# A routed mixture-of-experts block: first expert stage routed in five steps, 71 tiles per expert stage

**Profiler page.** How to read it: one execution, slowest core, us unless ns; L and a number is a source line. 1 busy time by engine, 2 the same in 40 slices (tenths; PEclk the granted TensorE clock), 3 DMA queues, 4 the chain that set the end, 5 groups by cost and what they waited for, 6 DMA issues and landing times.

```text
span 1642.4 us, 32650 instructions
## 1 busy us (share of the span) xinstructions
PE 1548.1 (94%) x10304; PEld 1422.8 (87%) x10304; DVE 1016.2 (62%) x3519; ACT 783.3 (48%) x2213; POOL 597.7 (36%) x896
## 2 busy tenths in 40 slices
PE   5489998999999999999999999999999999979995
PEld 5479997988998899899889988998998898868995
DVE  6766774665556556555656555565656556657776
ACT  1345555545444444444444444444444445435653
POOL 2776101322323332433233343324333321325466
PEclk9999999999999999999999999999999999979998
DMA  7294542000000000000000000000000001125477
GB/s 247 97 302 139 152 121 109 25 3 1 14 14 14 14 21 8 24 11 21 8 20 14 14 17 11 23 5 27 14 14 14 29 31 32 38 88 143 142 239 249
DMA packets 70878, 102.95 MB, mean 63 GB/s; under 512 B 9148, under 2 KB 58172, under 8 KB 70716
## 3 DMA queue, kind: packets, MB, share of 16 engines
q1 hardware_dynamic: 35580, 44.16, 9.1%
q0 software_dynamic: 12672, 34.69, 6.2%
q10 hardware_dynamic: 22464, 22.02, 4.0%
HBM read 58.56 MB, written 42.28 MB: 61 GB/s over the span
## 4 chain that ended last, share of the span: by engine, by line
PE 83%; DVE 7%; issue 4%; ACT 3%; DMA 2%; POOL 1%; ACTq 0%; SPq 0%; DVEq 0%; POOLq 0%
PE bank L480 18%; PE bank L481 18%; PE bank L482 18%; PE bank L645 6%; PE bank L663 6%; PE bank L652 5%; PE bank L644 3%; PE bank L664 3%; PE bank L530 2%; PE bank L560 2%; PE bank L503 1%; PE bank L493 1%; ACT area L900 1%; DVE wall_lo L991 1%; POOL area L1563 1%
## 5 line engine op out<-in xcount | busy, mean ns | idle before, releaser
L1563 POOL TENSOR_TENSOR area<-area,rsum 128x128 f32<-128x128 f32 (+1 forms) x512 | 248.6, 505 | 792.5 <-DVE rsum L1341 792.5
L762 ACT ACTIVATE area<-bank 128x512 f32<-128x512 f32 (+1 forms) x456 | 255.6, 562 | 391.7 <-PE bank L482 211.5
L480 PE MATMUL bank<-wall_hi,xhi 128*128 128x256 f32 (+2 forms) x1088 | 356.2, 327 | 10.3 <-DVE xlo L1214 9.8
L900 ACT ACTIVATE area<-area,nmax 128x128 f32<-128x128 f32 (+1 forms) x512 | 228.4, 447 | 259.0 <-DVE nmax L1335 258.7
L1347 DVE COPY area<-bank 128x384 f32<-128x384 f32 x256 | 142.5, 557 | 308.4 <-PE bank L652 307.5
L481 PE MATMUL bank<-wall_lo,xhi 128*128 128x256 f32 (+2 forms) x1088 | 321.8, 296 | 0.0
L482 PE MATMUL bank<-wall_hi,xlo 128*128 128x256 f32 (+2 forms) x1088 | 318.8, 293 | 0.0
L1335 DVE CUSTOM_DVE_ANT_0 area<-bank,causal 128x128 f32<-128x128 f32 (+1 forms) x512 | 162.7, 355 | 104.4 <-PE bank L645 99.3
L480 PEld LDWEIGHTS bank<-wall_hi,xhi 128*128 128x128 f32 (+1 forms) x1088 | 206.8, 190 | 16.8 <-issue 15.1
L480 PE MATMUL bank<-xhi,wall_hi 128*128 128x512 f32 x512 | 213.6, 417 | 2.5 <-DVE xlo L1318 2.5
L481 PEld LDWEIGHTS bank<-wall_lo,xhi 128*128 128x128 f32 (+1 forms) x1088 | 209.1, 192 | 0.2
(11 more groups left out here) (168 smaller groups left out, 2885.5 us busy)
## 6 DMA issues: line engine op xcount, KB each, us to landing
lo_plain<-ffn_w_dram SPq DMA_DIRECT2D x16, 608.0 KB, 7.7
lo_plain<-x_carry SPq DMA_DIRECT2D x72, 129.0 KB, 2.5
area<-x_slots SPq DMA_DIRECT2D x72, 128.0 KB
y_rows<-area ACTq DMA_DIRECT2D x36, 256.0 KB
hi_plain<-y_tokens ACTq DMA_DIRECT2D x12, 512.0 KB, 6.6
resid<-x_dram SPq DMA_DIRECT2D x8, 512.0 KB, 7.7
lo_plain<-qk_w_dram SPq DMA_DIRECT2D x8, 512.0 KB
out_dram<-resid ACTq DMA_DIRECT2D x8, 512.0 KB, 5.8
```

The lines of the kernel that those rows point to most:

```text
L480: mm(out_, a_hi, b_hi, start=start, stop=False, **kw)
L762: copy = lambda o, i: nc.scalar.activation(o, i, ACT.Copy)
L900: nc.scalar.activation(prob[b][:, cs], prob[b][:, cs], ACT.Exp, bias=nmax[:, b, i:i + 1], scale=-1.0, accum_out=psum_e[:, b, i:i + 1]).the ...
L1563: p.tensor_tensor(prob[b][:, cs], prob[b][:, cs], rsum[:, b, i:i + 1].to_broadcast([P, w]), ALU.mult).then_inc(norm_done, 1)
```

**Starting point.**

| what | value |
| --- | --- |
| time before, median of 3 (lowest to highest) | 1639.17 us (1638.95 to 1639.52) |
| the profiled execution's own time | 1644.57 us |
| its span in the profile | 1642.4 us |
| TensorE busy (share of the span) | 1548.1 us (94%) |
| VectorE busy | 1016.2 us (62%) |
| ScalarE busy | 783.3 us (48%) |
| GpSimd busy | 597.7 us (36%) |

**Reference program.**

```python
def ffn(x, gate_up, down, router_w):            # E = 8, H = 176, D = 256
    h = x.reshape(-1, D)                        # T = 4096 tokens
    probs = softmax(h @ router_w.T)
    vals, idx = top_k(probs, 2); vals = vals / vals.sum(-1)
    combine = zeros(T, E); combine[t, idx[t]] += vals[t]
    out = 0
    for e in range(E):
        gate, up = split(h @ gate_up[e].T, 2)
        out += combine[:, e, None] * (silu(gate) * up @ down[e].T)
    return out

x = x + 0.5 * ffn(layernorm(x), ...)
x = x + attention(layernorm(x), W_K, W_Q, W_V, W_O)   # causal, 16 heads of 128
x = x + 0.5 * ffn(layernorm(x), ...)
```

**Modification.** The 32 tiles in front of the first expert stage are routed in five steps of 4, 4, 8, 8 and 8 tiles instead of four of 8. Only the first three steps come before the expert tiles; the logits of the last two are copied aside, and their choice, ranks and slots run on VectorE between the expert tiles (`late_route`), as does the second phase of the list. The normalisation moves from VectorE to ScalarE (`norm_pair`, with a shift that GpSimd prepares). The list's first phase uses the counts after two and three steps and rounds its bound the other way, so that a tile is listed once it is filled. The zeroing of each expert's last rows is issued by ScalarE instead of SyncE, at tiles 15 to 22. Each of the two expert stages has 71 tiles in place of 72, the last of them stored by itself in the first stage.

```diff
 ALLT = G * TILES
-RB = 4
-RT = ALLT // RB
-RP = RT // 2
+SIZES = (4, 4, 8, 8, 8)
+RB = len(SIZES)
+RT = max(SIZES)
+FROM = tuple(sum(SIZES[:r]) for r in range(RB + 1))
+PAIRS = ALLT // 2
+PART_FROM = (0, 2, 3, RB + B * S // 512 - 1)
 HC = FH // 2
 
...
 SPARE = E * REGION
 UNROLL = 4
-MT = -(-((TOPK * B * S + E * (P - 1)) // P) // UNROLL) * UNROLL
+MT = TOPK * B * S // P + E - 1
+LISTED = -(-MT // UNROLL) * UNROLL
 FIRST = (24, 32)
 LEVELS = G + 1
 TO_TILE = 1.5 * 2 ** 23 * P
+RANKS_AT, GAPS_AT = (4, 8, 11), (3, 7, 11)
 FIRST_ADDS = (42, 43, 50, 51)
...
+NEED_LEVELS = (((range(2, 4),), (range(1, 6, 4),)),
                ((range(4, 8, 3),), (range(4, 7, 2), range(7, 9))))
 
 
...
         logits_done, route_step, gap_exp, rank_done = sem("logits_done"), sem("route_step"), sem("gap_exp"), sem("rank_done")
         s_zero, end_done = sem("s_zero"), sem("end_done")
-        s_scatter = [sem(f"s_scatter{i}") for i in range(3)]
+        shift_step, late_done = sem("shift_step"), sem("late_done")
+        s_scatter = [sem(f"s_scatter{i}") for i in range(len(PART_FROM))]
         list_step, s_list = sem("list_step"), sem("s_list")
         s_xin = [sem(f"s_xin{i}") for i in range(UNROLL)]
...
             def tile_list(f, ph):
 
                 sp.wait_ge(list_step, list_at(f, ph) + list_steps(f, ph))
-                i0, n = ph * FIRST[f], (FIRST[f], MT - FIRST[f])[ph]
+                i0, n = ph * FIRST[f], (FIRST[f], LISTED - FIRST[f])[ph]
                 for c, tab in enumerate((tab_row, tab_w)):
                     sp.dma_start(tab[0:1, i0:i0 + n], list_i[0:n, ph, c:c + 1]).then_inc(s_list, 16)
 
...
+                    if f == 0 and i == 8:
+                        sp.wait_ge(*scattered(3))
                     if i == FIRST[f]:
...
                         at += rows_of(i)
                     load_rows(f, i, at[i])
-                    zero_at = (4, 18)[f]
-                    if i == zero_at:
-                        sp.wait_ge(end_done, f + 1)
-                    if zero_at <= i < zero_at + E:
-                        zero_end(f, i - zero_at)
-                    if i == (16, 24)[f]:
+                    if f == 1 and i == 18:
+                        sp.wait_ge(end_done, 2)
+                    if f == 1 and 18 <= i < 18 + E:
+                        zero_end(i - 18)
+                    if i == (22, 24)[f]:
                         tile_list(f, 1)
                     if f == 0 and 6 <= i < 6 + 2 * QK_CHUNKS and i % 2 == 0:
                         load_qk(i // 2 - 3)
...
+            def late_route(i):
+
+                if i in (5, 13):
+                    ranks(3 + i // 8, RT, ln_ps)
 
...
+            def early_router(q):
+                r = max(r for r in range(RB) if FROM[r] <= 2 * q)
+                router(q, q % 2, banks[early_banks[r]], E * (2 * q - FROM[r]))
+
+            for q in range(PAIRS):
                 ln_transpose(q, xn_all[2 * q:2 * q + 2])
                 if q >= 1:
-                    router(q - 1, (q - 1) % 2, banks[(q - 1) // RP], 2 * E * ((q - 1) % RP))
-                if q > RP and q % RP == 1:
-                    ranks(q // RP - 1, RT, banks[q // RP - 1])
-            router(q, q % 2, banks[RB - 1], 2 * E * (RP - 1))
-            ranks(RB - 1, RT, banks[RB - 1])
+                    early_router(q - 1)
+                if q in RANKS_AT:
+                    r = RANKS_AT.index(q)
+                    ranks(r, SIZES[r], banks[early_banks[r]])
+            early_router(PAIRS - 1)
             ffn_tiles(0)
 
...
+            def zero_end(e):
+
+                act.wait_ge(end_done, 1)
+                end = act.value_load(tab_end[0:1, e:e + 1], min_val=0, max_val=E * REGION - P)
+                act.dma_start(x_slots[bass.ds(end, P), :].rearrange("p (a d) -> p a d", d=P), zeros).then_inc(s_zero, 16)
+
+            def norm_pair(q):
+
+                r = max(r for r in range(RB) if FROM[r] <= 2 * q)
+                act.wait_ge(rstd_done, r + 1)
+                act.wait_ge(s_x[q // 2], 16)
+                for t in (2 * q, 2 * q + 1):
+                    last = nc.scalar.activation(xn_all[t], rows(t // TILES, t % TILES * D, D), ACT.Identity, bias=shift_all[:, t:t + 1],
+                                                scale=rstd_all[:, t:t + 1])
+                last.then_inc(xn_done, 1)
+
+            def store_last():
+
+                act.wait_ge(y_done, MT)
+                act.dma_start(y_rows[(MT - 1) * P:MT * P, :], y_sb[(MT - 1) % UNROLL]).then_inc(s_y[(MT - 1) % UNROLL // 2], 16)
 
...
+                        gap(3 + i // 8, RT)
+                    if f == 0 and 15 <= i < 15 + E:
+                        zero_end(i - 15)
                     if f == 1:
...
+                result(f, MT - 2, (MT - 2) % UNROLL)
                 if f == 0:
-                    store(f, MT - 4, 0)
-                result(f, MT - 2, UNROLL - 2)
-                result(f, MT - 1, UNROLL - 1)
+                    store(f, MT - 3, (MT - 3) % UNROLL)
+                result(f, MT - 1, (MT - 1) % UNROLL)
                 if f == 0:
-                    store(f, MT - 2, 2)
+                    store_last()
                 else:
                     load_tokens(G - 1)
                     for g in range(len(OUT_AT), G):
...
 
             act.wait_ge(s_const, 16 * 5)
-            for q in range(RB * RP):
+            norm_pair(0)
+            norm_pair(1)
+            for q in range(PAIRS):
                 xnt_copy(q, q % 2, *([(logits_done, q - 1)] if q >= 2 else []))
-                if q > RP and q % RP == 1:
-                    gap(q // RP - 1, RT)
-                if q >= RB * RP - E + 1:
-                    split_ffn(0, (q - (RB * RP - E + 1),))
-            split_ffn(0, (E - 1,))
-            gap(RB - 1, RT)
+                if q + 2 < PAIRS:
+                    norm_pair(q + 2)
+                if q in GAPS_AT:
+                    gap(GAPS_AT.index(q), SIZES[GAPS_AT.index(q)])
+                if q >= PAIRS - E:
+                    split_ffn(0, (q - (PAIRS - E),))
             ffn_tiles(0)
 
...
                 for t in range(nt):
                     v.max(top[:, t, :], lg[:, t, :]).then_inc(route_step, 1)
+
+            def topk_i(r, nt):
+
+                at = route_at(r)
                 dve.wait_ge(route_step, at + 1 + nt)
                 passed()
                 for t in range(nt):
...
+                bound = -half if (f, ph) == (0, 0) else half
                 for i in range(2):
                     step(v.memset(pre[i][:, 0:32], 0.0))
...
                     m = len(part)
-                    step(v.scalar_tensor_tensor(out=upto[:, at:at + m, :], in0=ends[:, part.start:part.stop:part.step, :], scalar=half,
+                    step(v.scalar_tensor_tensor(out=upto[:, at:at + m, :], in0=ends[:, part.start:part.stop:part.step, :], scalar=bound,
                                                 in1=start.unsqueeze(1).to_broadcast([P, m, E]), op0=ALU.add, op1=ALU.subtract))
...
                     hidden(f, i, u)
                     if i >= 1:
                         hidden_lo(f, i - 1, (u - 1) % UNROLL)
-                    if f == 0 and i in (1, 3, 5):
-                        (list_need, list_prefix, list_out)[i // 2](0, 1)
-                    if f == 0 and i == 8:
+                    if f == 0:
+                        late_route(i)
+                    if f == 0 and i == 20:
                         rows_find(0, 0)
-                    if f == 0 and i == 9:
+                    if f == 0 and i == 21:
                         rows_out(0, 0)
                     if f == 0 and i in FIRST_ADDS:
...
                             topk_b(r, TILES, (a - 1) * TILES)
                         if h == 11:
...
                 if a + 2 < G:
                     rows_out(0, a + 2)
 
-            def batch_stats(r):
-                ln_stats(r * RP, RT, r * RT // TILES, (stat_step, 4 * r * RP) if r else None, r * RT)
-
-            def batch_norm(r):
-                ln_norm(r * RP, r, RP, r * RT // TILES, xn_all[r * RT:(r + 1) * RT], at=r * RT)
-
-            def batch_route(r):
-                topk_a(r, RT, banks[r])
-                topk_b(r, RT, r * RT)
-                slots_out(r, RT, r * RT, banks[r])
+            def early_stats(r):
+                ln_stats(FROM[r] // 2, SIZES[r], FROM[r] // TILES, (stat_step, 2 * FROM[r]) if r else None, FROM[r])
+
+            def early_choice(r):
+                topk_a(r, SIZES[r], banks[early_banks[r]])
+                topk_i(r, SIZES[r])
+                topk_b(r, SIZES[r], FROM[r])
+
+            def early_slots(r):
+                slots_out(r, SIZES[r], FROM[r], banks[early_banks[r]])
+
+            def keep_logits(i):
+
+                dve.wait_ge(logits_done, FROM[4 + i] // 2)
+                passed()
+                v.tensor_copy(late_lg[i], banks[early_banks[3 + i]][:, 0:RT * E]).then_inc(late_done, 1)
+
+            def late_route(i):
+
+                r = 3 + i // 8
+                if i in (0, 8):
```

(142 more changed lines are left out.)

**After the run.** About level: a run takes 0.47% less time than it did.

| | before | after |
| --- | --- | --- |
| time, median (lowest to highest) | 1639.17 us (1637.18 to 1639.91) | 1631.97 us (1631.04 to 1633.18) |
| ratio to before, 95% interval | | 0.9953 (0.9937 to 0.9968) |
| the profiled execution's own time, span | 1644.57 us, 1642.4 us | 1632.51 us, 1630.7 us |

The change makes the kernel 7.2 us faster, half of the 14.2 us forecast, and its time lies inside the range.

The account below looks back on a forecast made before the run. The prediction took TensorE to wait for VectorE where the change acts, the first expert tile standing behind a serial VectorE chain. Its terms, -18 + 6 + 2 - 4.2 = -14.2 us, gave 1625 us, between 1609 and 1636.

Parts of the forecast that it names:

- The start: Before the first expert tile: normalisations and sixteen tiles' routing leave VectorE's serial chain, 18 of at most 25 us saved, start near 68 us.
- Stalls of a busier VectorE: Among the first fifteen expert tiles: 14.4 us of routing now on VectorE, within every tile's chain, charged 6 us of stalls.
- Tile 24: At tile 24: the last sixteen scatters start only after the fifth step's slots, so it may wait; 2 us charged.
- Two tiles: In the two expert stages: one tile less in each, 2 x 2.12 = 4.2 us saved.
- The wait on a result store of 8.75 us near 112 us: Wait on a result store at 112.24 us, 8.75 us long: left as it is, no term in the sum.
- the strongest way to end slower: VectorE limits the first 24 tiles; late scatters and list hold tile 24 over 20 us: about 1645 us; slower given 0.04.

**Why the forecast had the direction right and the size twice too large.**

The main cause of the small gain: the first expert tile starts 19.2 us sooner, and almost three quarters of that is given back between the first tile and the end of the first expert stage, most of it at tile 24, which waits for all scatters of rows and for the zeroing of each expert's last rows. From the first tile to VectorE's first split of the attention's input, which ends the stage, it lasts 176.5 us with the change and 162.6 us in the kernel before with 71 tiles as its only change: 13.9 us more. On the same chip as that kernel the changed one took 177.4 us for it, started 18.3 us sooner, and was 3.2 us faster as a whole (1633.98 and 1637.15 us).

- **The start (forecast 18 us): right in size.** 85.71 to 66.54 us is 19.2. The forecast counted 18 of at most 25 us, 10.8 of them for the normalisations and 14.4 for the routing of sixteen tiles. Normalisations on ScalarE and five steps gave 3.8 us (81.4 us with the fourth and fifth steps put back ahead of the tiles, against 85.2 us with 71 tiles alone), the routing moved between the tiles 14.4 (81.4 against 66.9 us): what the forecast took off had to come off the normalisations.
- **Stalls of a busier VectorE (forecast 6 us): near in size, only in part for the reason given.** The first 24 tiles take 58.5 us without the wait at their end (66.54 to 132.23, less 7.2), against 54.1 us with 71 tiles alone (85.20 to 139.28): 4.4 us. TensorE's waits in that stretch grew only from 2.8 to 4.1 us. The other 3 us is its own busy time (51.3 and 54.3 us), in which it now has 32 matmuls more (1.7 us), the rank counts of the two moved steps. With these steps put back ahead of the tiles, and list and zeroing early, the same 24 tiles took 57.0 us, so the interleaving by itself made some 2 us of the 4.4; the rest stays open.
- **Tile 24 (forecast 2 us): this step failed.** It costs about 9 us: 7.2 us of waiting and 1.8 us because TensorE's granted clock is 0.50 for 4 us behind the wait. The forecast saw the late scatters, and charged a few microseconds of them. It did not follow the scatter stream: GpSimd stands 14.9 us for the fourth step's slots, then needs 1.27 us from one scatter to the next (0.96 and 0.30 between), 40.2 us for the 32 that are left, and so ends at 128 us, while the tiles arrive at 125. And it missed the second gate, the zeroing writes that ScalarE issues as late as tile 22. With the two routing steps alone moved earlier 5.9 us of the wait were left; with list and zeroing earlier too 0.4 us, and the kernel took 0.9923 of the time before in place of 0.9945 with the routing steps alone and 0.9953 to 0.9956 as changed. So some 3 to 5 us of the 9 came back as time. Other losses between the tiles grew meanwhile: TensorE waited 7.4 us for VectorE's rows in place of 3.7, and its granted clock was 0.83 from 110 to 120 us in place of 1.00.
- **Two tiles (forecast 4.2 us): right.** That part alone measured 4.6 us by the medians (ratio 0.9969, 0.9957 to 0.9980).
- **The wait on a result store of 8.75 us near 112 us (left as it was): misread, without harm to the sum.** The 8.75 us are the store's own time; TensorE's wait behind it was 1.7 us, with a granted clock of 0.83 from 120 to 130 us. In the profile of the kernel with 71 tiles alone a store took 7.62 us at the same place, TensorE waited 0.3 us and its clock stayed at 1.00. It was right to give it no place in the sum.

The cross-check comes from undoing the interleaving. With steps 4 and 5 ahead of the first tile, and list and zeroing early, the first tile starts 14.4 us later than in the changed kernel on the same chip (81.4 against 66.9 us), no wait stands at tile 24, and the time is the same: 1633.6 and 1633.98 us. So of the measured 7 us, the missing tiles are some 5 (by the ratio), the five steps with ScalarE's normalisations some 3 (0.9969 to 0.9950, with intervals as wide as that), and the interleaving nothing that can be measured. How the 0.1% to 0.2% between these parts divide exactly stays open.

Late scatters and the list at tile 24 were named as the strongest way to end slower, with over 20 us of waiting; as the change stands, scatters and zeroing cost 9 there. A loss of that size came only in a kernel in which the list ran beside GpSimd's weight splits (steps 4 and 5 ahead of the tiles, the list left at tiles 16 to 18: 1662.15 us).

**What to carry to other kernels.**

When work is moved behind a start, follow each resource that feeds the next gate to its new end: here a stream of scatters and a set of zeroing writes, neither of them waited for before, ended together 3 to 5 us after the tiles reached them. A gate held by several producers opens only when all are moved; moving one took 1.3 us off a wait of 7.2. And a chain brought forward by 15 us is worth its length only if no later gate stays at its own time.

**What the runs showed of the hardware.**

Several kinds of VectorE operation waited for a GpSimd operation that ran beside them. In the kernel with routing steps 4 and 5 ahead of the tiles and the list left at tiles 16 to 18, list operations that take 174 and 175 ns beside GpSimd's indirect DMAs took 2.11 us beside a GpSimd subtraction of 2.36 us and 0.94 us beside a GpSimd cast of 1.03 us, ending with them. Not every overlap cost time. Four list operations that started 13 to 16 ns before a GpSimd subtraction kept 174 to 186 ns, and the next one after each of them waited; but one that started 7 ns before it took 2.38 us. One of the four (start us, duration us):

```profile
125.96 0.17 DVE L1180 SCALAR_TENSOR_TENSOR area<-area,taken 128x16 f32<-128x16 f32 x1
125.98 2.37 POOL L1686 TENSOR_TENSOR wall_lo<-lo_plain,wall_hi 128x1024 fp32r<-128x1024 f32 x1
126.17 2.20 DVE L1181 COPY area<-taken 128x8 f32<-128x8 f32 x1
```

Operations that read one operand from PSUM kept their 335 ns in the same stretch, also where they began inside a GpSimd subtraction (count, busy us, mean ns). The reduction of the second row took 186 ns, but it was one of the four that began just before the subtraction:

```profile
L1270 DVE SCALAR_TENSOR_TENSOR area<-area,bank 128x176 f32<-128x176 f32 x13 | 4.4, 335 | 4.3 <-ACT area L852 4.3
...
L1219 DVE TENSOR_REDUCE area<-area 128x2 f32<-128x32 f32 x1 | 0.2, 186 | 0.0
```

The Trainium skill, page "SBUF — State Buffer", section "Who interferes with whom", says that a VectorE operation with two SBUF inputs contends with a GpSimd operation that reads SBUF, that copy, cast and tensor_scalar can enter a two-port mode in which the later of the two operations fully blocks, and that an operation with at most one SBUF input outside these modes does not contend. The trace agrees: 2.11 us for the operation with two SBUF inputs, 2.20 us for the copy and 0.94 us for the tensor_scalar, 335 ns for the one with an operand in PSUM. The page's statement that a tensor_reduce never contends on trn2 is not tested by this trace, as three operations of other kinds that began as early kept their time too. The waiting made small operations up to twelve times as long; the kernel in which fourteen of them stood between the tiles was 28 us slower than the changed kernel as a whole, and with the list ahead of the splits, and the zeroing earlier with it, that loss was gone (1633.6 us).
